# Early-fusion network on one core: another order of transposes and copies in the image network, score parts side by side and feature halves added on GpSimd in the memory scan

**Profile.** One profiled execution on the slowest core, in us unless ns is written; L12 is line 12 of the kernel. 1 busy time (PEld: TensorE's weight loads), 2 busy tenths in 40 slices (PEclk: granted clock), 3 DMA queues, 4 the chain that ended last, 5 costly groups with the idle time before them and its releaser, 6 DMA issues. The chain is left out here.

```text
span 4592.3 us, 117705 instructions
## 1 busy us (share of the span) xinstructions
PE 3972.5 (87%) x48492; PEld 3374.7 (73%) x48492; DVE 2471.1 (54%) x8074; ACT 549.6 (12%) x1173; POOL 651.3 (14%) x1708
## 2 busy tenths in 40 slices
PE   6999999999999999697657677898999989988687
PEld 5887888768888887454335576788998989986544
DVE  4444544244444452223656888787686775662422
ACT  0101011210010102211211110101000010001011
POOL 1000000000000000000002423232231231222121
PEclk9999999999999999787755555555555555556589
DMA  1000000000000000100003110101000000013111
GB/s 35 15 16 2 15 2 15 2 5 15 1 15 16 1 1 2 24 0 4 8 12 85 29 36 28 31 28 31 24 22 30 21 30 18 19 32 87 20 36 28
DMA packets 189733, 96.94 MB, mean 21 GB/s; under 512 B 139462, under 2 KB 172534, under 8 KB 188631
## 3 DMA queue, kind: packets, MB, share of 16 engines
q1 hardware_dynamic: 183574, 84.19, 7.8%
q10 hardware_dynamic: 4626, 7.39, 0.4%
q0 software_dynamic: 1280, 2.10, 0.2%
HBM read 76.11 MB, written 15.96 MB: 20 GB/s over the span
## 5 line engine op out<-in xcount | busy, mean ns | idle before, releaser
L1611 PE MATMUL sc_ps<-H,sc_cols 128*128 128x128 f32 x1536 | 393.8, 438 | 0.1
L1602 PE MATMUL sc_ps<-sc_h_now,sc_h_f 128*128 128x8 bf16 x11520 | 331.4, 168 | 40.2 <-DVE sc_h_now L1721 38.9
L340 PEld LDWEIGHTS im_acc<-im_cwt,im_chan 128*128 128x128 f32 x2048 | 268.7, 191 | 123.0 <-issue 123.0
L1602 PEld LDWEIGHTS sc_ps<-sc_h_now,sc_h_f 128*128 128x128 bf16 x11520 | 319.6, 104 | 45.3 <-DVE sc_h_now L1721 44.9
L1611 PEld LDWEIGHTS sc_ps<-H,sc_cols 128*128 128x128 f32 x1536 | 341.5, 327 | 0.7 <-POOL H L1502 0.2
L427 DVE COPY im_chan<-im_ring 128x512 f32<-128x512 f32 x256 | 173.6, 688 | 306.5 <-PE im_ring L296 306.5
L448 ACT ACTIVATE im_a<-im_acc 128x512 f32<-128x512 f32 x256 | 152.8, 597 | 1437.0 <-PE im_acc L340 1437.0
L338 PE MATMUL im_acc<-im_u,im_e 97*128 97x512 f32 x512 | 265.3, 599 | 37.5 <-DVE im_chan L427 37.5
L340 PE MATMUL im_acc<-im_cwt,im_chan 128*128 x2048 | 270.1, 274 | 0.0
L203 POOL DMA_DIRECT2D image_rows<-im_ho x16 | 9.5, 601 | 1821.0 <-DVEq L439 1821.0
L423 DVE COPY im_u<-im_ring 80x512 f32<-80x512 f32 x256 | 175.9, 687 | 145.1 <-PE im_ring L290 145.1
(11 more groups left out here) (387 smaller groups left out, 7003.4 us busy)
## 6 DMA issues: line engine op xcount, KB each, us to landing
sc_g_row<-mem_g_rows_dram SPq DMA_DIRECT2D x96, 256.0 KB, 3.5
im_wbd<-in_c_mix_dram SPq DMA_DIRECT2D x32, 400.0 KB, 5.9
sc_w_row<-mem_w_rows_dram SPq DMA_DIRECT2D x192, 64.0 KB, 2.5
sw_g_all<-sw_gates SPq DMA_DIRECT2D x8, 768.0 KB
mem_hist_h_dram<-sc_hist_h ACTq DMA_DIRECT2D x6, 512.0 KB, 3.6
mem_hist_dz_dram<-sc_hist_dz ACTq DMA_DIRECT2D x6, 512.0 KB, 4.6
mo_hist_dz<-mem_hist_dz_dram SPq DMA_DIRECT2D x8, 384.0 KB, 6.4
mo_hist_h<-mem_hist_h_dram SPq DMA_DIRECT2D x8, 384.0 KB, 6.6
```

Of the source, the lines that this page charges most:

```text
L340: mm = MM(acc[:, p % 2, m:512:4], chan[:, p % 2, m * 128:(m + 1) * 128], cwt[:, bass.ds(l, 1), :].rearrange("p a c -> p (a c)"), start=Fal ...
L1602: MM(score_h(g)[:, cc, b2 * QB:(b2 + 1) * QB], h_f[:, cc, w, a, (2 * b2 + g) * GW:(2 * b2 + g + 1) * GW], now(a, b2, m), start=n == 0, sto ...
L1611: mm = MM(hh(g), cols[:, b2, :], prod[:, g, a, b2 * GW:(b2 + 1) * GW], start=a + b2 == 0, stop=a + b2 == 2)
```

**Old kernel.**

| | us |
|---|---|
| median of three runs | 4595.69 |
| the profiled execution | 4594.02 |
| its span in the trace | 4592.3 |
| PE busy in it | 3972.5 (87%) |
| DVE busy in it | 2471.1 (54%) |
| POOL busy in it | 651.3 (14%) |
| image network, from the start of the trace to about | 1890 |
| memory scan, first to last gradient write (L1815) | 2476.3 to 4117.2 |

**Computes.**

```python
for sw, cw, cb in (...):
    x1 = _spectral_conv(x, sw)     # rfft2, mix 20 x 20 modes over channels, irfft2
    x2 = jnp.einsum('bchw,oc->bohw', x, cw) + cb[None, :, None, None]
    x = _gelu(x1 + x2)
```

```python
def step(carry, xs):
    g = jax.vmap(jax.grad(loss_fn))(cp, k_t, v_t)
    nm = ... m * s(e_t) - s(th_t) * gg ...
    np_ = ... p * (1.0 - s(a_t)) + m ...
    out_t = jax.vmap(_mlp, in_axes=(0, 0))(np_, q_t)
```

**Change tried.** It has three parts.

1. **Image network.** The first two activation transposes of group 0 are issued between the columns transform and the mixing, and the mixing waits only for the fills ahead of them. `turn_mixed` is called per k; for group 0, each k waits only for its own two mixing fills, and group 1's five follow at once. Behind `columns_inverse` of a later group come the transposes of parts 0 and 1; from then on part p+2 is transposed behind part p's convolution, and `turn_mixed` of group g+2 is spread over the parts 1 to 5 of group g. A part waits for `u` (part 0), accumulates the inverse transform, and only then waits for its `chan` copy. At the start of a layer the rows transform of group g waits only for the last layer's Gelus up to that group (the semaphore starts at `SEEN` = 34 in place of 2, so that the count can't be negative). DVE's drains follow the same order.
2. **Scores side by side.** In chunks 4 and 5 `forward_scores` takes the three parts of `h_now` side by side: for each earlier chunk, b2 and a three matmuls of 24, 16 and 8 columns in place of six of 8. The three sums stay apart in PSUM and DVE adds them with one reduction per group (`score_sum`), waits for it, and multiplies that by `wm`.
3. **Feature halves.** POOL waits for its two products and adds the second to the first; PE then sums over features with two float32 matmuls in place of four.

```diff
-        MIXED_AT = 4 * 8 + 10
+        MIXED_AT = 4 * 8 + 2 + 10
+        SEEN = 2 + NGRP * PH
...
-                        pe.wait_ge(acc_read, acc_base + 2)
                         have(f.base + f.n)
                         marks = {}
                         for g in range(NGRP):
+                            pe.wait_ge(acc_read, acc_base + 2 + PH * (g + 1))
                             rows_transform(f, g)
...
                         columns_transform(f, NGRP - 1)
-                        have(f.base + f.n)
+                        spec_at = f.n
+                        turned = [turn_activations(f, 0, p) for p in range(2)]
+                        have(f.base + spec_at)
                         mixing(f, NL * half + l)
-                        have(f.base + f.n)
-                        turn_mixed(f, 0)
+                        mixed_at = f.n
+                        for k in range(KG):
+                            have(f.base + mixed_at - 2 * (KG - 1 - k))
+                            turn_mixed(f, 0, k)
+                        turned_at = {0: f.n}
+                        for k in range(KG):
+                            turn_mixed(f, 1, k)
+                        turned_at[1] = f.n
                         for g in range(NGRP):
-                            have(f.base + f.n)
+                            have(f.base + turned_at[g])
                             columns_inverse(f, g)
-                            if g + 1 < NGRP:
-                                turn_mixed(f, g + 1)
-                            chan_at = turn_activations(f, g, 0)
+                            u_at = f.n
+                            if g:
+                                turned = [turn_activations(f, g, p) for p in range(2)]
                             for p in range(PH):
                                 n = acc_base + g * PH + p
-                                nxt = turn_activations(f, g, p + 1) if p + 1 < PH else None
-                                have(f.base + chan_at)
+                                if p == 0:
+                                    have(f.base + u_at)
...
                                 MM(acc[:, p % 2, :], e2[0:97, :], u[:, p, :, :] ...)
+                                have(f.base + turned[p])
                                 for m in range(4):
                                     mm = MM(acc[:, p % 2, m:512:4], chan ...)
                                 mm.then_inc(acc_full, 1)
-                                chan_at = nxt
+                                if p + 2 < PH:
+                                    turned.append(turn_activations(f, g, p + 2))
+                                if g + 2 < NGRP and 1 <= p <= KG:
+                                    turn_mixed(f, g + 2, p - 1)
+                                    turned_at[g + 2] = f.n
...
-                            ins.then_inc(prod_ready, 1)
+                            ins.then_inc(halves_ready, 1)
+                            pool.wait_ge(halves_ready, 2 * t + g + 1)
+                            P.tensor_tensor(four(prod[:, g, :, :], n)[:, 0], four(prod[:, g, :, :], n)[:, 0], four(prod[:, g, :, :], n)[:, 1], ALU.add).then_inc(prod_ready, 1)
...
-                            for cc in range(c):
+                            for cc in range(c if c >= APART else 0):
+                                for b2 in range(2):
+                                    for a in range(2):
+                                        for w in range(3):
+                                            MM(score_h3(g)[:, 0:3 - w, cc, b2 * QB:(b2 + 1) * QB], h_f[:, cc, w, a, (2 * b2 + g) * GW:(2 * b2 + g + 1) * GW],
+                                               top(h_now[:, g, 0:3 - w, (2 * a + b2) * QB:(2 * a + b2 + 1) * QB]), start=a + w == 0, stop=True, skip_group_check=True)
+                            for cc in range(c if c < APART else 0):
...
-                            for a in range(2):
-                                for b2 in range(2):
-                                    mm = MM(hh(g), cols[:, b2, :], prod[:, g, a, b2 * GW:(b2 + 1) * GW], start=a + b2 == 0, stop=a + b2 == 2)
+                            for b2 in range(2):
+                                mm = MM(hh(g), cols[:, b2, :], prod[:, g, 0, b2 * GW:(b2 + 1) * GW], start=b2 == 0, stop=b2 == 1)
...
                             dve.wait_ge(wm_ready, 2 * (t - NC) + g + 1)
-                            weigh(s, coef_y, score_h, g, k, (scaled, minus_v, this_chunk))
+                            if c >= APART:
+                                V.reduce_sum(score_sum[:, g, 0:c, :], score_h3(g)[:, :, 0:c, :].rearrange("p m c j -> p c j m"), AX.X).then_inc(score_summed, 1)
+                                dve.wait_ge(score_summed, 2 * (t - APART * NC) + g + 1)
+                            weigh(s, coef_y, (lambda g: score_sum[:, g, :, :]) if c >= APART else score_h, g, k, (scaled, minus_v, this_chunk))
```

More of the change, by code:

```diff
@@ L277, in mixing, with turn_mixed @@
                             mm.then_inc(filled, 1)
[L279 to L284, removed]
+                def turn_mixed(f, g, k):
+                    ps = fill(f)
+                    for q in range(4):
+                        mm = T(ps[0:80, q * 128:(q + 1) * 128], mixed[:, k, g, q // 2, q % 2, :], ident[:, :])
+                    mm.then_inc(filled, 1)
                 def columns_inverse(f, g):
@@ L346, in _ @@
                     acc_at += NL * LAYER_ACC
[L348 removed]
+                    pe.wait_ge(acc_read, acc_at + SEEN)
                     f = Fills(at)
@@ L404, in _ @@
                         columns(NGRP - 1)
+                        for p in range(2):
+                            V.tensor_copy(chan[:, p, :], drain(f)).then_inc(drained, 1)
                         for k in range(KG):
@@ L412, in _, with turned @@
                                 V.tensor_scalar(dst[:, :, 1, :, y:y + 10, 1], src[:, :, :, :, 0], -1.0, None, ALU.mult).then_inc(drained, 1)
[L414 removed]
+                        def turned(g, k):
+                            src = drain(f)[0:80, :].rearrange("p (n o) -> p o n", o=C)
+                            V.tensor_copy(half_t[0:80, g % 2, :].rearrange("p (o k n) -> p o k n", k=KG, o=C)[:, :, k, :], src).then_inc(drained, 1)
+                        for g in range(2):
                             for k in range(KG):
[L416 to L419 removed]
+                                turned(g, k)
                         for g in range(NGRP):
@@ L423, in _ @@
                                 V.tensor_copy(u[0:80, :, q:q + 4, :], src).then_inc(drained, 1)
-                            if g + 1 < NGRP:
-                                turned(g + 1)
+                            if g:
+                                for p in range(2):
+                                    V.tensor_copy(chan[:, p, :], drain(f)).then_inc(drained, 1)
                             for p in range(PH):
-                                V.tensor_copy(chan[:, p % 2, :], drain(f)).then_inc(drained, 1)
+                                if p + 2 < PH:
+                                    V.tensor_copy(chan[:, p % 2, :], drain(f)).then_inc(drained, 1)
+                                if g + 2 < NGRP and 1 <= p <= KG:
+                                    turned(g + 2, p - 1)
                     at += NL * LAYER_FILLS
```

21 lines of the change are left out of this document (10 added, 11 removed).

**Forecast.** PE was taken to bound the image network and scan chunks 3 to 5, DVE chunks 0 and 1, chunk 2 lying between. Image -57 and scan -88 make -145 from 4594.0, forecast 4450 us; range 4402 to 4500.

**After the run.** New time over old: 0.9675, so faster.

The changed kernel took 4450.33 us (median of four runs, 4436.39 to 4461.0) against 4597.11 us beside it: a ratio of 0.9675, 95% interval 0.9655 to 0.9696. The profiled execution has a span of 4448.7 us, 143.6 less than before. The last output copy of the image network starts at 1840.4 us instead of 1900.3 (59.9 less; the "about 1890" of the table before is 10 short), the scan takes 1557.5 us from first to last gradient write instead of 1640.9 (83.4 less), and the stages between and behind differ by -5.5 and +5.2.

A forecast was written before the change was run, and what follows sets the result against it.

The forecast's parts named there:

- Image network: Image layers: PE's four waits for DVE, 65.2 us, shrink to 1.0 us a layer in group 0; 57 us go.
- the finer Gelu wait: Start of an image layer: PE's wait for the last Gelu, 6.9 us in all, goes but was counted as nothing.
- PE's cut in the scan: PE per scan step: halved feature sums save 2.05 us; wide scores save 2.7 in chunk 4, 3.4 in chunk 5.
- DVE's reductions: Chunks 4 and 5: two added reductions a step, 0.35 and 0.40 us each, cost DVE 0.76 and 0.87 us a step.
- POOL's add on DVE: All scan chunks: POOL's add lengthens DVE's chain by 0.3 us a step, 29 us over 96 steps.
- The rival of the bare add: Scan: every POOL add lies bare on DVE's chain, 90 us in place of 29, total 4511 us; chance 0.10.
- the sums can't become later: Scan: the feature sums L1611 are not delayed by POOL's add, 0.47 us against 1.0 saved.
- Hand-over between the engines: Scan steps exceed the longer of PE's work and DVE's chain: 0.8 us, plus 0.2, in chunk 3, 0.7 and 0.9 after.
- Little hindrance: Scan: PE and DVE hardly hinder each other, so the scan gives 134 us, total 4403 us; chance 0.12.
- Slower: Scan: DVE bounds every chunk, PE's cut buys nothing, adds and reductions are paid in full, 4653 us; chance 0.03.
- The image network keeps its waits: Image network: the ten-copy backlog pushes each later copy, none of the 57 us comes, 4507 us; chance 0.05.
- the waits only change their name: Whole kernel: both parts cancel or waits are only renamed, time within 14 us of before; chance 0.02.

The follow-up runs named there:

- the idle add: Kernel before plus one POOL add of two spare SBUF tiles behind each pair of products, its result awaited by nobody: 4610.29 us, ratio 1.0036.
- the other order: Changed kernel with PE's forward_scores(1) issued ahead of forward_past(0) from chunk 3 on: 4457.93 us, ratio 0.9703.
- A POOL write that holds nothing itself: Kernel before plus one POOL memset of spare columns behind each pair of products, reading nothing: 4603.15 us, ratio 1.0013.

**Why the prediction was right.**

The time was right, 4450 against 4450.33, and so was its split: -57 and -88 forecast, -59.9 and -83.4 measured in the profiled executions. That it was met to 0.3 us is luck: the same kernel gave 4460.70 the second time, and errors of up to 0.33 us a step cancel below. Step by step:

- **Image network: right, also in its inner working.** The remaining wait of 1.0 us a layer in group 0, DVE's end 12.3 to 12.5 us behind the mixing, and nothing in groups 1 to 3 were all found. The waits fell by 65.2 - 7.6 = 57.6 us. That the finer Gelu wait is worth nothing held within a few us; the 6.9 us were rightly left out of the sum.
- **PE's cut in the scan: mis-sized, by 0.6 to 0.9 us a step.** The forecast had PE busy for 12.0, 14.8, 12.9 and 14.7 us in chunks 2 to 5; it is 12.61, 15.47, 13.84 and 15.52. The feature sums were costed at 8 x 256 ns = 2.05 us a step, but a record costs more in a shorter run. In the timeline of chunk 4, first of the kernel before, then of the changed one:

```profile
3547.79 2.05 PE L1611 MATMUL sc_ps<-H,sc_cols 128*128 128x128 f32 x8
```
```profile
3458.50 1.20 PE L1641 MATMUL sc_ps<-H,sc_cols 128*128 128x128 f32 x4
```

  A run of eight takes 2.05 us and one of four 1.20: the four that go save 0.85 per group, 1.7 a step. The kernel before had the row that says so: its L1632 runs as four and takes 1.20 us. Of the busy time 1.34 to 1.54 went in chunks 3 to 5. The clock is a part of the difference: granted at 0.51 to 0.53 before, it stands at 0.50 after, all at the lower level (1.2 GHz). L1632's matmuls, which no edit touches, show it (they are L1662 after):

```profile
L1632 PE MATMUL sc_ps<-sc_y_prod,sc_rows 128*128 128x128 f32 x768 | 222.6, 443 | 0.0
```
```profile
L1662 PE MATMUL sc_ps<-sc_y_prod,sc_rows 128*128 128x128 f32 x768 | 230.6, 456 | 0.0
```

  Before, 23 of its 192 runs of four were shorter than 1.20 us, down to 0.69, and all 23 lie, wholly or in part, in short stretches granted at the upper level (2.4 GHz); after, none is shorter, and no such stretch lies within the six windows. Per step that is 0.13, 0.10 and 0.01 us in chunks 3 to 5; the rest of the difference is open. The scores' cut was 2.38 and 3.11 us where 2.7 and 3.4 were taken. (The records of L1602 were to fall by 3456; they fall by 6912, to 4608, and the 3456 wide ones are new.)
- **DVE's reductions: right.** L1775 takes 344 to 409 ns where 0.35 and 0.40 us were worked out; alone they add 0.86 and 1.01 us a step where 0.76 and 0.87 were taken.
- **POOL's add on DVE: right, but for chunk 0.** 0.3 us a step was taken on DVE's chain; DVE's busy time rose by 0.15, 0.34, 0.34 and 0.24 us a step in chunks 0 to 3. The steps of chunks 0 and 1 rose by 0.14 and 0.23, where 0.3 and 0.25 were forecast. The add is paid as the hold itself and as the products moved behind it; the second part was not in the prediction, which had the moved products spare DVE something. Late steps of chunk 1 lose (17.60 for 16.86 us in the last but one), early ones gain (12.50 for 12.93 at its start). The gain is the halved sums', not the add's: with the idle add alone that step takes 12.95. The rival of the bare add fell: 90 us over 96 steps would be 0.94 us a step. That the sums can't become later failed in chunk 0, where PE waited 10.9 us for the add, but without a price, as DVE waited for the sums for 1.0 us in the whole scan.
- **Hand-over between the engines: forecast too small in chunks 3 and 5.** DVE's busy time plus 2.0 is 14.9, 16.1 and 16.4 us in chunks 3 to 5 after; the steps exceed it by 1.4, 1.0 and 1.7, where 1.0, 0.7 and 0.9 were taken. Chunk 3 came out 0.33 us and chunk 5 0.33 us longer than forecast. PE's waits for `coef_y`, named in advance, are a part of that: the other order takes 0.33 us from chunk 5. Chunk 4 hit its 17.15 because two errors, DVE's chain and the excess, cancel.
- **Rivals.** "Little hindrance" fell: it gave the scan 134 us, and 83.4 came, since the halves pass on only some 0.65 of each us of PE's cut. "Slower" fell, since PE's cut is worth 16 x (0.84 + 1.60 + 2.74) = 83 us in chunks 3 to 5, net of what it adds to DVE. "The image network keeps its waits" and "the waits only change their name" fell with the 57.6 us, and with the 63 that the image part gives alone.

**What to carry to other kernels.**

Where two in-order engines hand work back and forth within a step, neither one's busy time bounds it alone: here a microsecond taken from the busier engine through the halves gave 0.63 to 0.69, with the cost of the add already in it. Where it went can be read from the other engine's waits, less the work added to that engine (0.85, 1.00 and 1.05 us for 0.84, 0.96 and 1.07 measured). But a wait that is already short does not say that a cut is worth nothing: behind the wide scores the halves still gave 0.81 and 1.17. Price a run of instructions from a run of the same length, as a shorter run can cost more per instruction. And before work goes to an idle engine whose reads hold a busy one, as POOL's hold DVE's here, look also at which of its later instructions move, and beside what they then run.

**What was not expected.**

The two scan parts were thought to hide each other and added up: 1.75 us alone and 1.60 together in chunk 4, 2.64 and 2.74 in chunk 5. A POOL write that holds nothing itself (DVE's L1709 at 0.18 us within its 0.42) still lengthened the steps of chunk 1 by 0.21 us, by moving the reading products behind it. And where DVE sets the pace on the whole, PE's cut still shortened the early steps of a chunk: the first of chunk 1 go from 12.93 to 12.50 us, though DVE's longest wait for PE in that chunk came to 1.3 us in all; it lies in its first four steps.
